# Weight casts moved from the expert stage to the first stage, and a reordered seam before the projections

### What is the reference?

```python
xn = _layernorm(x, axis=-1)
# attention
q, k, v = xn @ Wq.T + bq, xn @ Wk.T + bk, xn @ Wv.T + bv     # 16 heads of 128
probs = softmax(causal(q @ k.T / sqrt(128)))
attn = (probs @ v) @ Wo.T + bo
# feed-forward
logits = xn @ router_w + router_b
topk_w = softmax(top_k(logits, 2))
combined = sum over the 2 experts e of topk_w[e] * silu(xn @ expert_w[e] + expert_b[e])
y = xn + combined @ proj_w + proj_b
ffn = norm_w * y / sqrt(mean(y * y) + 1e-6)
out = x + attn + ffn
```

### What does the change do?

The sixteen casts to po move from the expert stage into the first stage, gated by PE's groups. The load of the first cat tile is issued while the last head runs; for that cat lies over the tiles of the even heads in SBUF. The reload of W from po also waits for the first two gathers of y.

```diff
     es_e = ExitStack()
+    cat = sb("cat_s", [128, NH * 256], BF16, es_e)
     yb = [sb(f"yb{i}", [128, D], F32, es_e) for i in range(2)]
-    cat = sb("cat_s", [128, NH * 256], BF16, es_e)
...
             if g == DONE[NM - 1][0]:
                 y_store(NM - 1)
+                q.wait_ge(p_s, UBASE[(NH - 1) * NT])
+                q.wait_ge(p_pv, (NH - 1) * 8)
+                q.wait_ge(s_ot[0], 16 * ((NH - 1) * 4 + 1))
+                cat_load(0)
                 q.wait_ge(d_po, 16 * 16)
+                q.wait_ge(d_y, 32)
                 for j in range(ND):
                     q.wait_ge(p_w, PHASES * ND - ND + j + 1)
                     q.dma_start(out=W[j][:], in_=dpo[j]).then_inc(d_pw if j < 8 else d_wo, 16)
...
         q.wait_ge(s_ot[0], 16 * NH * 4)
         q.wait_ge(s_ot[1], 16 * NH * 4)
-        cat_load(0)
         x_load(0)
         x_load(1)
...
+        def cast_piece(k, group):
+            q.wait_ge(p_g, group)
+            q.dma_start(out=dpo[k], in_=dpw[k] if k < 8 else dwo[k - 8], max_dma_last_dim=2048).then_inc(d_po, 16)
...
         weights(2)
         weights(3)
+        for k in range(5):
+            cast_piece(k, 19 + 3 * k)
         weights(4)
+        for k in range(5, 10):
+            cast_piece(k, 20 + 3 * k)
         weights(5)
...
         for k in range(8):
             for s in range(5 * k, min(5 * k + 5, NS)):
                 gather(s)
+                if s < 4:
+                    cast_piece(10 + s, 51 + 4 * s)
+            if k == 0:
+                cast_piece(14, 69)
+                cast_piece(15, 73)
             if 6 + k < 12:
                 weights(6 + k)
             experts(8 + k)
...
-            for k in range(4 * c, 4 * c + 4):
-                q.wait_ge(p_moe, c * NS + 2 + 8 * (k % 4))
-                q.dma_start(out=dpo[k], in_=dpw[k] if k < 8 else dwo[k - 8], max_dma_last_dim=2048).then_inc(d_po, 16)
```

More of the change, by code:

```diff
@@ L405, in y_store, with cat_load @@
                         ).then_inc(s_y[m % 3], 16)
+        def cat_load(b):
+            q.dma_start(out=three(cat.ap(), 256),
+                        in_=dcat[:, :, b * 256:(b + 1) * 256].rearrange("h d t -> d h t")).then_inc(d_cat, 16)
         for m in range(3):
@@ L428, in sync_program @@
                     q.dma_start(out=W[j][:], in_=dpo[j]).then_inc(d_pw if j < 8 else d_wo, 16)
-        def cat_load(b):
-            q.dma_start(out=three(cat.ap(), 256),
-                        in_=dcat[:, :, b * 256:(b + 1) * 256].rearrange("h d t -> d h t")).then_inc(d_cat, 16)
         def x_load(t):
```

### Where does the old version spend its time?

One profiled execution on the slowest core, in us unless ns is written; L12 is line 12 of the kernel. 1 busy time (PEld: TensorE's weight loads), 2 busy tenths in 40 slices (PEclk: granted clock), 3 DMA queues, 4 the chain that ended last, 5 costly groups with the idle time before them and its releaser, 6 DMA issues.

```text
span 2579.6 us, 43116 instructions; the slowest of 8 cores (2556.3 to 2579.6 us)
## 1 busy us (share of the span) xinstructions
PE 2308.4 (89%) x13454; PEld 1196.8 (46%) x13454; DVE 1148.3 (45%) x2368; ACT 891.2 (35%) x1719; POOL 390.6 (15%) x244
## 2 busy tenths in 40 slices
PE   4899999999997899768998689986899859999999
PEld 2454444444444454444544445544455424444444
DVE  4550011111116445675456764656646516454444
ACT  3511111111115444565445654455544511111110
POOL 0000011111101000200002000020000025566563
PEclk8899999999997899779998789987899879999999
DMA  9953488888639676995758977689766684444442
GB/s 251 249 91 71 107 189 187 181 188 192 170 116 146 152 181 180 171 180 136 181 158 169 171 149 190 164 178 170 156 179 171 198 279 154 158 171 173 162 147 98
DMA packets 282787, 433.06 MB, mean 168 GB/s; under 512 B 49200, under 2 KB 231248, under 8 KB 272336
## 3 DMA queue, kind: packets, MB, share of 16 engines
q0 software_dynamic: 119712, 164.70, 36.8%
q1 hardware_dynamic: 144432, 257.21, 32.2%
q10 hardware_dynamic: 18432, 8.40, 1.3%
HBM read 432.93 MB, written 116.39 MB: 213 GB/s over the span
## 4 chain that ended last, share of the span: by engine, by line
PE 77%; DMA 8%; ACT 4%; DVE 4%; issue 4%; DVEq 3%; ACTq 1%; POOL 0%; SPq 0%; POOLq 0%
PE psM L691 19%; PE psG L642 17%; PE psE L811 8%; PE psE L798 8%; PE psG L603 8%; PE psO L748 5%; PE psS L714 4%; PE psP L731 3%; DMA xgt<-xg 3%; DMA cat<-ot 2%; ACT pr L1189 2%; PE psT L579 2%; DVEq L996 1%; PE psM L685 1%; DVE nmax L992 1%
## 5 line engine op out<-in xcount | busy, mean ns | idle before, releaser
L691 PE MATMUL psM<-W,xgt 128*128 x2496 | 605.4, 383 | 22.8 <-DMA xgt<-xg 18.0
L642 PE MATMUL psG<-xnT,wr 128*128 128x512 bf16 x2048 | 448.6, 379 | 0.0
L992 DVE TENSOR_REDUCE nmax<-psS 128x1 f32<-128x1024 f32 (+7 forms) x256 | 253.1, 989 | 277.2 <-PE psS L718 153.2
L1189 ACT ACTIVATE pr<-psS,nmax 128x1024 bf16<-128x1024 f32 (+7 forms) x384 | 331.1, 862 | 120.8 <-DVE nmax L992 119.4
L691 PEld LDWEIGHTS psM<-W,xgt 128*128 128x128 bf16 x2496 | 236.4, 98 | 272.1 <-issue 40.3
L642 PEld LDWEIGHTS psG<-xnT,wr 128*128 128x128 bf16 x2048 | 198.7, 98 | 232.5
L731 PE MATMUL psP<-cb_s,pr 128*128 128x128 bf16 x2176 | 210.2, 238 | 89.2 <-ACT pt L1206 38.3
L714 PE MATMUL psS<-kt,qt 128*128 128x512 bf16 (+3 forms) x640 | 211.3, 400 | 80.3 <-ACT pr L1189 77.6
L1206 ACT COPY pt<-psP 128x128 bf16<-128x128 bf16 (+7 forms) x256 | 163.4, 638 | 306.4 <-PE psP L731 304.5
L731 PEld LDWEIGHTS psP<-cb_s,pr 128*128 128x128 bf16 x2176 | 161.0, 107 | 185.3 <-issue 152.7
L603 PE MATMUL psG<-wr,xnT 128*128 128x512 bf16 x1024 | 234.8, 391 | 3.6 <-DMA wr<-wv 3.6
(11 more groups left out here) (137 smaller groups left out, 2087.1 us busy)
## 6 DMA issues: line engine op xcount, KB each, us to landing
xgt<-xg SPq DMA_DIRECT2D x156, 512.0 KB, 4.6
W<-ew POOLq DMA_DIRECT2D x64, 1024.0 KB, 51.0
xg<-xgst SPq DMA_DIRECT2D x39, 512.0 KB
y<-ys SPq DMA_DIRECT2D x156, 128.0 KB, 4.8
xt<-x SPq DMA_DIRECT2D x16, 1024.0 KB, 10.3
wr<-wqk POOLq DMA_DIRECT2D x8, 2048.0 KB, 24.4
qk<-gst SPq DMA_DIRECT2D x128, 128.0 KB
W<-po SPq DMA_DIRECT2D x16, 1024.0 KB, 29.9
```

The source lines that it names most:

```text
L642: mm = q.matmul(psG[n % 5][:, :], wr[chunk % 3][:, j * 512 + hl * 128:j * 512 + (hl + 1) * 128], xnT[:, j * S + nk * 512:j * S + (nk + 1) ...
L691: mm = q.matmul(psM[m % 2][:, :], xgt[m % 3][:, j * 128:(j + 1) * 128], W[j][:, bass.ds(place[m], 512)], start=j == 0, stop=False)
L992: q.tensor_reduce(nmax[:, 2 * b:2 * b + 1], psS[:, o:o + n], AX.X, ALU.max, negate=True).then_inc(v_max, 1)
L1189: q.activation(pr[g % 3][:, lo:hi], psS[:, o:o + hi - lo], AF.Exp, bias=nmax[:, 2 * b + half:2 * b + half + 1], accum_out=rsum[:, 2 * b + ...
```

### How long did it take before?

| | |
|---|---|
| time, median of 3 runs | 2590.51 us (2584.76 to 2601.81) |
| profiled execution: time, span of its slowest core | 2581.2 us, 2579.6 us |
| spans of the 8 cores | 2556.3 to 2579.6 us |
| PE, DVE, ACT, POOL busy | 89%, 45%, 35%, 15% |
| share of the chain that ended last: PE, DMA | 77%, 8% |

### What did the forecast say?

The prediction took PE to bound the first two of the three places changed, first and expert stage. It summed +8 - 8 - 3 = -3 us on 2590.5, and a little more for less contention between cores: 2585 us, range 2566 to 2603.

### What happened to the run time?

| | before | after |
|---|---|---|
| time, median (4 runs each) | 2596.16 us | 2627.07 us |
| profiled execution: time, slowest core's span | 2581.2, 2579.6 us | 2644.67, 2643.1 us |
| first stage ends (last query/key matmul; mean of 8 cores) | 781.2 us | 846.9 us |
| expert stage, first to last expert matmul (mean) | 1176.0 us | 1157.3 us |
| last expert matmul to last projection (mean) | 541.2 us | 542.0 us |

What follows compares the result with a forecast made beforehand.

Steps and rivals of the forecast that it cites:

- one stall of 8 us: First stage, at gather 5: issued behind group 73, wanted at 371 us, expected 35 us to land; +8 us.
- The step that failed: First stage: ten casts fall into the value groups, where DMA has room, six beside the first gathers; one stall, about 8 us.
- one cast more ahead of it: First stage, gather 5: one gather already took 30.9 us to land; with a cast more ahead, 35 us expected.
- credited 8 of the 18 us: Expert stage: sixteen casts go away; of PE's 18.0 us in six waits for xgt, 8 us credited as gain.
- against -3: Seam: cat wait of 4.4 us melts into the second combined tile's wait, W reload about 10 us later; perhaps 3 us gained.
- +8 - 8 - 3: Whole kernel: first-stage stall +8, expert-stage gain -8, seam gain -3; sum -3 us on 2590.5.
- The way to the other side that I named: Strongest slower case: reload's tail delays bob by 10 us, first-stage stall 20 us, no gain from casts; 2620 us.

### Why was the prediction wrong?

The forecast was 2585 us, 2566 to 2603, most likely no change; measured were 2627 us, slower by 1.3%. The first stage, to which one stall of 8 us was charged, lost 66.

**The main cause.** Sixteen casts of 1 MB in 200 us of the first stage fill the DMA engines, and the first stage ends 66 us later (781 to 847 us, mean of the cores). 1 MB took 8.7 us of all sixteen engines there, and the first ten casts came every 10.3 us, into a stage whose engines were already 23% busy from 150 to 200 us and 42% from 200 to 250. In the latter stretch the share of DMA time went from 0.42 to 1.09, a cast took about 38 us to land (at most 61, later on) instead of 13, and a store of v (the values, 128 KB, issued by SP) 14.7 us instead of 1.8. Put back into the expert stage with all else as changed, the kernel took 1.001 of the time before and the first stage ended at 781 us. With half the bytes in the same places and order, the first stage lost 16 us instead of 66.

Of the 66 us (mean of the cores) PE waited 49: 36 for gathered tiles, 6 for psG (the output of its groups, whose copies wait for the stores of v), and 6 for copies of transposed tiles. The matmuls of queries, keys and gathered tiles were busy 13 us longer, at a lower granted clock. The stores, though slowed most, are thus the small part, and the late gathers the large one.

**The step that failed** is the first: that the casts "fall into the value groups, where the DMA engines have room", and cost one stall of about 8 us. I saw room in the DMA share but did not multiply: sixteen casts and how long one holds the engines, over the stretch between their gates. Pool's queue took 36.8% of 2579.6 us for 164.7 MB in the whole profile before, 5.8 us for 1 MB. Even at that price a cast every 10.3 us adds 0.56 to shares of 0.23, 0.42 and 0.53 (from 150, 200 and 250 us). That leaves nothing for a burst from 200 us on, and under that load 1 MB took 8.7 us. I also looked at one gather and put one cast more ahead of it (35 us to land instead of 30.9); on core 3 it took 72 us, because the delay had grown over 200 us.

The place of that stall was right, its size was not. PE waited 35 us on one core (23 to 38 us by core for its longest wait) for the gather that stands behind the last cast, with casts ahead of it in Pool's queue that took 50 us and more to land. Issuing two casts after the following gathers won back 18 of the 66 us; the other 48 stayed, as waits for several gathers in turn. With only the first ten casts in the first stage the loss was 11 us.

The Trainium skill, "DMA: Bandwidth & Descriptors", section "Issuing engines are not separate DMA queues", says that DMAs of the scalar, sync and gpsimd engines run on the same 16 DMA engines and interleave. The traces agree: the stores of v issued by SP slowed from 1.8 to 14.7 us with Pool's casts beside them, and took 1.8 us again with the casts put back.

**The expert stage** gained 18.7 us (1176.0 to 1157.3, mean), where I had credited 8 of the 18 us that PE waited for expert tiles. Nearly all of that wait went (mean of the cores 14.9 to 2.1 us). The sign was right and the size less than half of it; the other 6 us are not traced to a wait.

**The seam** came out even, as forecast (541.2 to 542.0 us, against -3). The early load of cat took away its wait (0.5 to 6.0 us by core), and a wait for the reload of W, up to 14.6 us, took its place, because the reload now starts after the gather. Neither counts: the wait for the second combined tile, 23.2 us before and 20.2 us after on one core, ends last, and Pool's load of bob (a bias) still holds the gather of that tile.

**The clock** adds a part that I had not summed. On cores 2 and 3 the granted clock stood at 0.81 from 450 to about 590 us, after the stall, with PE busy throughout; core 3:

```profile
450.00:500.00 50.00, 50.00 (x228) 22.63 (x227) 5.73 (x8) 7.70 (x10) 5.95 (x6) 0.81 0.57 138
```

The query and key matmuls were busy for 478 us on that core, against 449 us on the slowest core before. These two cores end the first stage 87 us late, the other six 46 to 72, 59 in the mean. Of the seven profiled executions only this one shows it in the first stage: with two casts issued after the following gathers the stage lost 48 us and all cores were at 1.00 from 500 us on. In the other three runs of the changed kernel the mean span of the cores is 2611 us, 7 less than in the profiled one. So some 7 of the 66 us seem to belong to that one execution, and 59 to the change; why those two cores were held back stays open.

So the sum was +8 - 8 - 3; it measured +66 - 19 + 1 in the profiled executions. The way to the other side that I named, 2620 us, had a 20 us stall, no gain from the casts and 10 us lost at the seam. The time came near it by luck: by a much larger loss in the first stage, a full gain in the second and nothing lost at the seam.

### What carries over to other kernels?

Before moving transfers into a stage that looks free, multiply: the engine time of one by their number, over the stretch between the gates, plus the share already there. A sum near 1 made a backlog here, and what paid were short stores with few buffers and, far more, gathers queued behind. Spacing the same bytes over the whole stage brought the loss from 66 to 22 us, and the whole back to the time before, not below it (ratio 0.997, 0.992 to 1.001). A transfer that something waits for belongs ahead of bulk ones in the same queue.

### What did the runs show of the hardware that I had not expected?

- Pool's casting DMAs (fp32 to bf16, here mostly HBM to HBM) cost the sixteen engines 8.7 us per MB written when they fill the queue, while the core moves about 144 GB/s at a share of 1.07. With 63% of the queue used it was 8.0 us per MB (3.53 MB in 45 us), so the price is mostly the casts' own. Whether the engines or the memory behind them set it, no run here separates.
- Full DMA engines alone do not hold PE: with the casts spread over the stage, DMA was at 1.02 to 1.06 from 350 to 600 us on core 5 and PE never waited. The stall came near 720 us, where PE waited for the copy of a transposed tile.
- In one execution the granted clock of cores 2 and 3 stood at 0.81 from 450 to about 590 us, after the stall, with PE busy throughout; cores 0 and 1 of the same die and the four of the other, with waits as long, showed 1.00 there. It is neither of the levels 1.00 (2.4 GHz) and 0.50 (1.2 GHz), and the matmuls bear it out: core 3 did 228 matmuls in 50 us where 281 to 293 are usual. The Trainium skill, "TensorE: Matmul & The Clock Gate", Part 1, describes a third state of 13/16 (0.812), a peak-current limit that takes the whole die. The number agrees; that it took two of a die's four cores does not.
